# A four-stage transformer block on one core: where values are normalised, which engine scales, and which engine sums

## Chip, core and metric

One Trainium2 chip, one of its cores. The metric is device time in microseconds (us) of one execution, from host inputs laid out in HBM to the result in HBM; lower is better. The engines of the core are called TensorE (PE in the rows), VectorE (DVE), ScalarE (ACT), GpSimd (POOL) and SyncE (SP). All data are 32-bit floats.

## What is computed

The input `x` is 4 x 512 tokens of 128 numbers, with a context of 4 x 154 vectors of 96. Four stages each add to `x`:

```python
x = x + tanh(g_xattn[0]) * L0_xattn(layernorm(x), ctx)   # stage a: 8 heads of 64
x = x + tanh(g_ffn[0])   * L0_ffn(layernorm(x))          # stage b
x = x + tanh(g_xattn[1]) * L1_xattn(layernorm(x), ctx)   # stage c: 16 heads of 8
x = x + tanh(g_ffn[1])   * L1_ffn(layernorm(x))          # stage d

# stage c, and a likewise: q, k, v by head
attn = softmax(q @ k.T * scale + mask)     # 154 columns per head
out  = concat(attn @ v) @ Wo

# stage b: each token attends over its own 16 heads, then 8 gated experts
h    = rmsnorm(y);  q = h @ Wq + bq;  k, v = split((h @ Wdown + bdown) @ Wup + bup)
y    = y + softmax(q k / sqrt(8)) v @ Wo + bo
h2   = rmsnorm(y);  gate = softmax(h2 @ Wg + bg)
out  = y + sum_e gate[e] * (h2 @ We[e])

# stage d: product keys, 8 heads, the 16 best of 32 x 32 sums
h    = gelu(xn @ table_down[best]) * softmax(scores[best])
out  = sum(h * table_up[best])
```

## The kernel before

**Folding.** A first block (up to about 100 us) loads the weights and multiplies those that meet anyway. For each of the 4 batches it makes `G` (queries against keys, so that a score is one matmul of the normed tile) and `VW` (values times the output matrix, 128 columns per chunk of 128 of the 1232 = 8 x 154 probability columns). TensorE writes into PSUM, VectorE copies `VW` out, ScalarE copies `G`.

**Tiles and stages.** The 2048 tokens are 16 tiles of 128 rows, held in SBUF as `xs`; `x_of(t)` is tile t. Attention work comes in units of 8 heads: unit 0 is stage a, units 1 and 2 are stage c (`U_OF`). A unit is: `scores` (three PSUM banks, 154 columns per head), `unit_max` on VectorE, `exps` on ScalarE (eight exponentials, each with a row sum), `unit_rec` (reciprocal, VectorE), `norm` (GpSimd multiplies all 1232 probabilities of each row by it), `turn_prob` (10 transposes in three groups on TensorE, through bank 7), `prob_out` (ScalarE copies them to `prob_t`), `values` (10 chunks times `VW`, bank 7), `unit_res` (VectorE adds to the tile).

Stage b: `moments`, `mean_var`, `var_eps` (VectorE), a power of -0.5 on GpSimd (`rsqrt_var`), `normed`, a second mean square from the first (`b_moments2`, `b_pow2`), transpose `turn("b")`, `b_tqkv`, `b_qkv`. The attention over 16 heads is made of GpSimd products (`b_qk`, `b_av`, 1024 elements each, two halves) and VectorE sums (`b_sum_qk`, `b_sum_av`), with `b_largest`, `b_shift`, `b_aexp` (ScalarE), `b_sum`, `b_norm` between. Then `b_tavt`, `b_tatt` (output matrix), `b_x2`, `b_sq`, `b_mean_square`, `b_pow3`, the transposed x2, `b_tgate`, `b_logits`, `b_gexp`, `b_gates`. The eight experts are two matmuls of 512 columns into bank 3 (`b_ty`), and `b_experts` on VectorE: each of 8 results is multiplied by its gate and added, even ones into `x2`, odd ones into `odd`; `b_both` adds the two (L1186), `b_res` adds to the tile.

Stage d: normed with a second power (`d_moments2`, `d_pow2`, `d_scale`), one matmul for all key scores (`d_tsim`), `d_sim`, the 16 best per head by three passes of `d_top`, exponentials, candidates (`d_cands`), three passes of `d_ctop`, `d_zsum`, `d_zinv`, `d_floor`, `d_over`. For each of 8 heads GpSimd multiplies a 32 x 32 grid (`d_sums`, L593, `NSUM` = 2 buffers) and VectorE keeps what is at least `floor` (`d_mask`, L1311: one instruction that reads `sums` twice, `NEXP` = 2 buffers); TensorE transposes and adds the grids (`d_weights`, L886, 8 matmuls per head). `d_ht`, `d_gelu`, `d_gw`, `d_out_`, `d_fin` and a store of the tile close it.

**Order.** Every engine has one queue, written by hand as `body(i)`: 22 passes (`TILES + DEPTH`, `DEPTH` = 6), and in each pass the steps of several tiles, as `b_x2(i - 3)`. An instruction starts when those ahead of it on its engine are out and the steps that it waits for are done. `LINES` gives each step its place on a semaphore. `SHARED` lists who uses the PSUM banks 3, 4, 7, the three score banks and the probability buffers, in order: `vacated` waits for the user before. A line such as L513 or L593 is that of a helper which all tiles share.

Of the kernel before, what the change touches and what calls it, by code (L numbers as in the profile page):

```python
# [32 lines left out]
BELOW = 1.0 - 2.0 ** -21  # L33

# [31 lines left out]
def flamingo_kernel(nc, d_x, d_ctx_t, d_mask, d_rows, d_cols, d_wk0, d_wqt0, d_wvt0, d_wout0, d_f_wq, d_f_wdt, d_f_wup, d_f_bd, d_f_wo, d_f_wg, d_f_we, d_wk1, d_wqt1, d_wv1, d_wo1, d_pk_wq, d_pk_keys, d_pk_down, d_pk_up, d_out):  # L66
    es = ExitStack()
    with es:
# [11 lines left out]
        VW = sb("VW", [P, BATCH, 3, CHUNKS * D])  # L80
# [23 lines left out]
        with ExitStack() as tmp:  # L104
# [17 lines left out]
            wo1 = scratch("wo1", [P, D])  # L122
# [111 lines left out]
            def _(dve):  # L234
# [18 lines left out]
                dve.tensor_scalar(wqkv[:, D:3 * D], ps[:, 0, 0:2 * D], g1, None, ALU.mult).then_inc(V("wdu"), 1)  # L253
                dve.tensor_tensor(bqkv[:, D:3 * D], ps[:, 0, 2 * D:4 * D], row("bup"), ALU.add).then_inc(V("bkv"), 1)
# [31 lines left out]
            def _(pe):  # L286
                pe.wait_ge(fold_in, 16 * NF)
                pe.matmul(ps[:, 0, 0:2 * D], f_wdt[:, :], f_wup[:, :], start=True, stop=True)
# [17 lines left out]
                def products(b):  # L306
# [93 lines left out]
        floor = sb("floor", [P, PH])  # L400
        zsum = sb("zsum", [P, PH])
        zinv = sb("zinv", [P, PH])
        NSUM, NEXP = 2, 2
# [1055 lines left out]
```

## Time and profile before

| | us |
|---|---|
| median of 3 runs | 1106.1 |
| lowest and highest run | 1091.4, 1119.6 |
| the profiled execution, its time | 1099.7 |
| the profiled execution, its span | 1098.0 |
| first store of a tile, last store | 299.9, 1096.1 |

The span runs from the first to the last instruction; what is left of the time lies around it. The granted TensorE clock is 1.00 at 2.4 GHz, 0.50 at 1.2 GHz; its mean over this execution is 0.85. In the rows, `out<-in` names what is written and read, `x8` is a count, and `<-` names who ended the wait ahead of an instruction.

### The profile page before, as it was taken

Reading aid. Unit: us, or ns where it says so; the run is one execution under the profiler, and the core shown is the slowest. Engines: PE = TensorE matmul, PEld = TensorE weight load, DVE = VectorE, ACT = ScalarE, POOL = GpSimd, SP = SyncE. Lnnn points to the kernel's source line nnn. Section 1 sums busy time; section 2 is a strip of 40 time slices with the busy share of each in tenths; the row PEclk is TensorE's granted clock in tenths of the full one; section 3 lists DMA queues with packets and bytes.
Section 4 is the critical chain, followed back from the end, with each engine's and each line's share of the span. In section 5 each row is a group of like instructions: output and inputs, shape, how many; then the busy total and the mean of one; then the engine's idle time right before and its main releaser. Section 6 shows DMA issues by size and latency. Waiting matters only on the chain.

```text
span 1098.0 us, 14995 instructions
## 1 busy us (share of the span) xinstructions
PE 805.2 (73%) x4332; PEld 586.0 (53%) x4332; DVE 824.9 (75%) x2914; ACT 367.0 (33%) x1239; POOL 643.2 (59%) x363
## 2 busy tenths in 40 slices
PE   5997557776887877777776868586867777776745
PEld 5996324354555555555555555455554646463635
DVE  1644244587979898979797888888887899877775
ACT  0222123343334343433433343343342525232310
POOL 0000335277776767676768585848485868675635
PEclk9998556788869798989698989889897989887967
DMA  6000000000000000000000000000000000000000
GB/s 192 7 13 1 0 0 1 1 0 1 4 1 1 3 1 3 1 3 1 3 1 3 1 3 1 3 1 3 1 4 0 3 1 4 1 3 1 4 0 5
DMA packets 5538, 7.74 MB, mean 7 GB/s; under 512 B 944, under 2 KB 4400, under 8 KB 5264
## 3 DMA queue, kind: packets, MB, share of 16 engines
q10 hardware_dynamic: 1584, 3.83, 1.1%
q1 hardware_dynamic: 3872, 2.95, 1.1%
q8 instruction: 35, 0.57, 0.2%
q14 instruction: 47, 0.39, 0.1%
HBM read 5.73 MB, written 1.05 MB: 6 GB/s over the span
## 4 chain that ended last, share of the span: by engine, by line
PE 27%; POOL 24%; DVE 17%; issue 15%; ACT 7%; DVEq 0%; POOLq 0%
POOL sums L593 8%; PE ps L886 6%; PE ps L775 5%; POOL prod L577 5%; PE ps L793 4%; POOL prob_even L551 4%; POOL prod L564 4%; ACT prob_even L646 2%; PE ps L898 2%; DVE best L1206 2%; PE ps L856 2%; DVE wexp L1311 2%; ACT prob_t L659 2%; POOL prob_odd L551 2%; DVE rest L1208 2%
## 5 line engine op out<-in xcount | busy, mean ns | idle before, releaser
L593 POOL TENSOR_TENSOR sums<-sim 128x1024 f32<-128x1024 f32 x128 | 264.4, 2068 | 101.4 <-DVE wexp L1311 79.2
L1311 DVE SCALAR_TENSOR_TENSOR wexp<-sums,floor 128x1024 f32<-128x1024 f32 x128 | 202.6, 1595 | 35.6 <-PE ps L886 32.0
L659 ACT ACTIVATE prob_t<-ps 128x512 f32<-128x512 f32 x144 | 75.9, 527 | 314.3 <-PE ps L793 314.3
L886 PE MATMUL ps<-ident,wexp 128*128 128x128 f32 x1024 | 164.1, 315 | 22.2 <-DVE wexp L1311 22.1
L886 PEld LDWEIGHTS ps<-ident,wexp 128*128 128x128 f32 x1024 | 145.0, 167 | 35.9 <-DVE wexp L1311 24.9
L793 PE MATMUL ps<-ident,prob_even 128*128 128x128 f32 x320 | 71.5, 352 | 73.7 <-POOL prob_even L551 27.8
L808 PE MATMUL ps<-VW,prob_t 128*128 128x128 f32 x960 | 123.1, 286 | 2.2 <-ACT prob_t L659 2.2
L808 PEld LDWEIGHTS ps<-VW,prob_t 128*128 128x128 f32 x960 | 116.9, 200 | 5.5 <-ACT prob_t L659 3.5
L564 POOL TENSOR_TENSOR prod<-qkv 128x1024 f32<-128x1024 f32 x32 | 87.1, 2742 | 49.4 <-DVE qkv L1055 49.4
L775 PE MATMUL ps<-G,xt_c 128*128 128x462 f32 (+1 forms) x192 | 97.6, 592 | 10.5 <-ACT prob_odd L646 9.5
L793 PEld LDWEIGHTS ps<-ident,prob_even 128*128 128x128 f32 x320 | 47.1, 178 | 108.3 <-POOL prob_even L551 65.5
L646 ACT ACTIVATE prob_even<-ps,nmax 128x154 f32<-128x154 f32 x256 | 95.4, 407 | 7.5 <-DVE nmax L1028 7.5
L577 POOL TENSOR_TENSOR prod<-att,qkv 128x1024 f32<-128x1024 f32 x32 | 89.8, 2826 | 3.5 <-ACT att L686 3.5
L551 POOL TENSOR_TENSOR prob_even<-prob_even,rinv 128x1232 f32<-128x1232 f32 x32 | 78.6, 2456 | 20.2 <-DVE rinv L1036 20.2
L1026 DVE TENSOR_REDUCE nmax<-ps 128x6 f32<-128x924 f32 x48 | 53.5, 1114 | 39.4 <-PE ps L779 30.1
L513 POOL TENSOR_TENSOR rs_a<-var_a,half 128x1 f32<-128x1 f32 x16 | 8.8, 550 | 123.5 <-DVE var_a L972 123.2
L856 PE MATMUL ps<-we,av_t 128*128 128x512 f32 x64 | 47.6, 835 | 35.3 <-DVE sq L1178 34.5
L551 POOL TENSOR_TENSOR prob_odd<-prob_odd,rinv 128x1232 f32<-128x1232 f32 x16 | 35.9, 2244 | 59.1 <-DVE rinv L1036 59.1
L646 ACT ACTIVATION_READ_ACCUMULATOR prob_even<-ps,nmax 128x1 f32 x256 | 57.5, 225 | 0.0
L898 PE MATMUL ps<-up,gel 128*128 128x128 f32 x256 | 43.0, 337 | 10.3 <-DVE gel L1321 10.3
L1077 DVE TENSOR_REDUCE av<-prod 128x64 f32<-128x1024 f32 x32 | 38.8, 1211 | 15.4 <-POOL prod L577 15.4
L646 ACT ACTIVATE prob_odd<-ps,nmax 128x154 f32<-128x154 f32 x128 | 47.7, 405 | 6.8 <-DVE nmax L1028 6.8
(181 smaller groups left out, 1524.1 us busy)
## 6 DMA issues: line engine op xcount, KB each, us to landing
xs<-in_x ACTq DMA_DIRECT2D x1, 1024.0 KB, 12.7
out_x<-xs SPq DMA_DIRECT2D x16, 64.0 KB, 1.5
cbuf<-in_ctx_t SPq DMA_DIRECT2D x4, 153.8 KB, 2.4
pk_wq<-in_pk_wq SPq DMA_DIRECT2D x1, 512.0 KB, 6.2
we<-in_f_we ACTq DMA_DIRECT2D x1, 512.0 KB, 8.6
down<-in_pk_down ACTq DMA_DIRECT2D x1, 512.0 KB, 9.8
up<-in_pk_up ACTq DMA_DIRECT2D x1, 512.0 KB, 11.1
row_sb<-in_rows SPq DMA_DIRECT2D x1, 326.0 KB, 8.3
```

Of the source, the lines that this page charges most:

```text
L551: pool.tensor_tensor(pr, pr, rinv[:, u, :].unsqueeze(2).to_broadcast([P, UNIT, CTX]), ALU.mult)\
L564: pool.tensor_tensor(prod[:, k, :].rearrange("p (h g d) -> p h g d", g=FH, d=FD), q.unsqueeze(2).to_broadcast([P, n, FH, FD]), kk.unsqueez ...
L577: pool.tensor_tensor(prod[:, k, :].rearrange("p (h d g) -> p h d g", g=FH, d=FD), att[:, k * n:(k + 1) * n, :].unsqueeze(2).to_broadcast([ ...
L593: pool.tensor_tensor(sums[:, h % NSUM, :, :], sim[:, h, :].unsqueeze(2).to_broadcast([P, KEYS, KEYS]), sim[:, PH + h, :].unsqueeze(1).to_b ...
L646: ins = act.activation(prob[u][:, h * CTX:(h + 1) * CTX], ps[:, h // 3, (h % 3) * CTX:(h % 3 + 1) * CTX], ACT.Exp, bias=nmax[:, u, h:h + 1 ...
L659: act.activation(prob_t[:, 4 * r:4 * r + n, :], ps[:, BANK7, 0:n * P].rearrange("p (c n) -> p c n", n=P), ACT.Copy).then_inc(done(f"u{u}_a ...
L775: mm = pe.matmul(ps[:, k, 0:n], xt[s][:, :], rhs, start=True, stop=(s == "a"))
L793: mm = pe.transpose(ps[0:n, BANK7, (c % 4) * P:(c % 4 + 1) * P], prob[u][:, c * P:c * P + n], ident[:, :])
L808: mm = pe.matmul(ps[:, BANK7, 0:D], prob_t[0:n, c, :], rhs, start=(c == 0 and u != 0), stop=(c == CHUNKS - 1))
L856: pe.matmul(ps[:, BANK3, :], x2_t[:, :], we[:, r * BANK:(r + 1) * BANK], start=True, stop=True)\
L886: mm = pe.matmul(ps[:, WBANK + c // 4, (c % 4) * P:(c % 4 + 1) * P], wexp[:, h % NEXP, c * P:(c + 1) * P], ident[:, :], is_transpose=True, ...
L1311: dve.scalar_tensor_tensor(out=wexp[:, h % NEXP, :], in0=e, scalar=floor[:, h:h + 1], in1=e, op0=ALU.is_ge, op1=ALU.mult).then_inc(done(f" ...
```

## The change

1. Units 1 and 2 keep their probabilities unnormalised. `turn_prob` waits for the exponentials alone, `VC` holds the plain values of the second attention (64 = 8 x 8 columns per chunk, folded by a matmul with a piece of the identity), and `unit_on` on VectorE multiplies the 128 x 64 result by the reciprocals into `av_c`. New steps: `turn_oc` (transpose, TensorE), `oc_out` (copy, ScalarE), `values_out` (times `wo1`, TensorE), `c_res` (VectorE) in place of two residual additions. Unit 0 is as before.
2. `normed` is made by ScalarE, as Identity(rs * x + nb), where `neg_mean` (VectorE) makes nb = -rs * mean. Stage b needs a second such tile (`b_resid`, `xr_b`) for its residual.
3. One power per norm: the layer norm followed by an rms norm becomes one factor. For stage b the power takes two columns (`var` 2 wide). `b_moments2`, `d_moments2`, `b_pow2`, `d_pow2`, `d_scale` are gone; `b_qkv` is a plain addition.
4. `b_ratio` makes one number on VectorE, ScalarE makes the gates (`b_gates`) and scales the eight expert results into `y_g` (`b_scaled`, two sets of four); `b_tsum` on TensorE adds x2 and the eight by nine products with the identity; `b_res` reads that sum from PSUM. `b_experts` and `b_both` are gone.
5. The folded weights of stage b put the values apart from the keys, so that `b_qk` and `b_av` read consecutive columns.
6. `NSUM` 2 to 3, `NEXP` 2 to 4, `DEPTH` 6 to 5, a step `nfloor` behind `floor` that no step in use reads (`d_mask_act` is defined and not called), and every engine's body in a new order, with new lists for the shared banks.

```diff
-        VW = sb("VW", [P, BATCH, 3, CHUNKS * D])
+        VW = sb("VW", [P, BATCH, CHUNKS * D])
+        VC = sb("VC", [P, BATCH, 2, CHUNKS * VN])
...
+                                mm = pe.matmul(ps[0:n, 5 + c // 8, (c % 8) * VN:(c % 8 + 1) * VN], v_flat[:, at:at + n],
+                                               ident[:, (u - 1) * VN:u * VN], start=True, stop=True)
...
-        NSUM, NEXP = 2, 2
+        NSUM, NEXP = 3, 4
...
         @block.gpsimd
-                v = qkv[:, D:3 * D].rearrange("p (g e) -> p e g", e=2 * FD)[:, FD:2 * FD, :]
+                v = qkv[:, 2 * D:3 * D].rearrange("p (d g) -> p d g", g=FH)
...
             def body(i):
+                d_sums(3, i - 5)
+                b_av(0, i - 3)
+                b_av(1, i - 3)
+                d_sums(4, i - 5)
+                norm(0, i - 2)
+                d_sums(5, i - 5)
+                rsqrt_var("d", i - 4)
+                b_pow3(i - 3)
                 d_sums(6, i - 5)
                 d_sums(7, i - 5)
                 rsqrt_var("a", i - 1)
-                norm(1, i - 3)
                 rsqrt_var("b", i - 2)
-                b_pow2(i - 2)
+                rsqrt_var("c", i - 3)
                 b_qk(0, i - 2)
                 b_qk(1, i - 2)
-                norm(2, i - 3)
                 d_sums(0, i - 4)
...
         @block.scalar
+            def normed(s, t):
+                wait(act, f"{s}_nb", t)
+                wait(act, f"{s}_txt", t - 1)
+                act.activation(xn[s][:, :], x_of(t), ACT.Identity, bias=nb[s][:, 0:1], scale=rs[s][:, 0:1])\
+                    .then_inc(done(f"{s}_xn"), 1)
...
+            def b_scaled(r, t):
+                wait(act, f"b_ty{r}", t)
+                wait(act, "b_gates", t)
+                if r == 0:
+                    wait(act, "b_tsum", t - 1)
+                for e in range(4 * r, 4 * r + 4):
+                    ins = act.activation(y_g[:, e, :], ps[:, BANK3, (e % 4) * D:(e % 4 + 1) * D], ACT.Copy,
+                                         scale=gate[:, 2, e:e + 1])
+                ins.then_inc(done(f"b_y{r}"), 1)
...
             def body(i):
+                b_scaled(1, i - 2)
+                normed("b", i - 1)
+                turned("b", i - 1)
+                d_exps(i - 3)
+                normed("c", i - 2)
+                turned("c", i - 2)
+                b_resid(i - 1)
+                exps(1, i - 2)
                 prob_out(1, 0, i - 2)
+                normed("a", i)
                 prob_out(1, 1, i - 2)
                 turned("a", i)
                 prob_out(1, 2, i - 2)
+                exps(2, i - 2)
                 b_aexp(i - 1)
                 prob_out(2, 0, i - 2)
                 prob_out(2, 1, i - 2)
                 prob_out(2, 2, i - 2)
                 exps(0, i)
                 d_gelu(i - 3)
+                oc_out(i - 2)
                 b_aavt(i - 1)
                 b_sq(i - 1)
+                prob_out(0, 0, i)
                 b_ax2t(i - 1)
                 prob_out(0, 1, i)
                 prob_out(0, 2, i)
+                normed("d", i - 2)
+                b_gexp(i - 1)
                 turned("d", i - 2)
+                b_gates(i - 1)
+                b_scaled(0, i - 1)
                 d_sim(i - 2)
...
         @block.tensor
+            def b_tsum(t):
+                vacated(pe, "b_tsum", t)
+                pe.matmul(ps[:, BANK3, 0:D], ident[:, :], x2[:, :], start=True, stop=False)
+                wait(pe, "b_y0", t)
+                wait(pe, "b_y1", t)
+                for e in range(EXPERTS):
+                    mm = pe.matmul(ps[:, BANK3, 0:D], ident[:, :], y_g[:, e, :], start=False, stop=(e == EXPERTS - 1))
+                mm.then_inc(done("b_tsum"), 1)
```

The new body of TensorE, in order: `d_weights(5, i-5)`, `b_tsum(i-3)`, `turn b`, `b_tqkv(i-2)`, `d_weights(6)`, `turn c(i-3)`, `scores(1, i-3)`, `d_weights(7)`, `turn_prob(1,0)`, `scores(2, i-3)`, `turn_prob(1,1)`, `turn a(i-1)`, `turn_prob(1,2)`, `d_out_(i-5)`, `values(1)`, `turn_prob(2,0)`, `d_weights(0, i-4)`, `scores(0, i-1)`, `turn_prob(2,1)`, `d_ht(0)`, `turn_prob(2,2)`, `d_ht(1)`, `values(2)`, `turn_oc(i-3)`, `b_tavt(i-2)`, `values_out(i-3)`, `b_tatt`, `d_weights(1)`, `turn_prob(0,0)`, `b_tx2t`, `turn_prob(0,1)`, `b_tgate`, `d_weights(2)`, `turn_prob(0,2)`, `b_ty(0)`, `turn d(i-3)`, `values(0, i-1)`, `d_weights(3)`, `d_tsim(i-3)`, `b_ty(1)`, `d_weights(4)`.

VectorE's new body begins with `d_mask(1, i-4)` and ends with `d_over(i-3)`, `d_gw(i-4)`, `neg_mean("a")`, `b_sum_qk`, `unit_rec(1)`, `unit_max(2, i-2)`, `d_mask(0, i-3)`; `b_res(i-2)` stands in its middle, behind `d_top(1, i-3)`, and `neg_mean("c", i-2)` behind `d_top(2, i-3)`.

## Rows read from the trace of the kernel before

**Rows 1.** The page: busy us, share of the span and instructions of each engine

```profile
PE 805.2 (73%) x4332; PEld 586.0 (53%) x4332; DVE 824.9 (75%) x2914; ACT 367.0 (33%) x1239; POOL 643.2 (59%) x363
```

**Rows 2.** Stretches of one turn: busy us (instructions) by engine, clock, DMA share, GB/s

```profile
480.30:537.35 57.05, 43.99 (x232) 31.02 (x232) 48.43 (x180) 21.49 (x75) 40.48 (x23) 0.86 0.01 2
...
sum 285.14, PE 214.91 PEld 151.46 DVE 244.71 ACT 107.43 POOL 204.62; mean PE 42.98 PEld 30.29 DVE 48.94 ACT 21.49 POOL 40.92
```

**Rows 3.** Single lines: duration ns min/median/max, first and last start in us, shapes

```profile
L593 POOL TENSOR_TENSOR sums<-sim x128: 1901/1912/2892, 237.8 to 1085.7; 128x1024 f32<-128x1024 f32 x128
...
L1311 DVE SCALAR_TENSOR_TENSOR wexp<-sums,floor x128: 1269/1284/3272, 247.3 to 1088.6; 128x1024 f32<-128x1024 f32 x128
...
L1289 DVE SCALAR_TENSOR_TENSOR floor<-cbest,zinv x16: 334/1502/1923, 242.3 to 1065.5; 128x8 f32<-128x8 f32 x16
...
L1186 DVE TENSOR_TENSOR x<-x,sq x16: 292/1178/1367, 156.5 to 997.0; 128x128 f32<-128x128 f32 x16
...
L564 POOL TENSOR_TENSOR prod<-qkv x32: 2329/2352/3343, 130.7 to 969.1; 128x1024 f32<-128x1024 f32 x32
...
L577 POOL TENSOR_TENSOR prod<-att,qkv x32: 2783/2827/2853, 138.0 to 978.7; 128x1024 f32<-128x1024 f32 x32
```

**Rows 4.** Time line of VectorE: start us, us, line, operation, wait before it

```profile
481.76 2.44 DVE L1311 SCALAR_TENSOR_TENSOR wexp<-sums,floor 128x1024 f32<-128x1024 f32 x1
...
485.27 1.37 DVE L1186 TENSOR_TENSOR x<-x,sq 128x128 f32<-128x128 f32 x1
...
493.46 1.12 DVE L1026 TENSOR_REDUCE nmax<-ps 128x6 f32<-128x924 f32 x1 [0.43 <-PE ps L779]
```

**Rows 5.** Time line of GpSimd in the same turn

```profile
480.88 2.24 POOL L551 TENSOR_TENSOR prob_even<-prob_even,rinv 128x1232 f32<-128x1232 f32 x1
483.08 1.52 POOL L513 TENSOR_TENSOR d_sc<-d_sc,half 128x1 f32<-128x1 f32 x1
484.58 1.91 POOL L593 TENSOR_TENSOR sums<-sim 128x1024 f32<-128x1024 f32 x1
```

**Rows 6.** Groups of one turn (480.3 to 537.35): busy us, mean ns, idle before, releasers

```profile
L593 POOL TENSOR_TENSOR sums<-sim 128x1024 f32<-128x1024 f32 x9 | 18.3, 2030 | 4.6 <-DVE wexp L1311 4.2 <-DVE sim L1300 0.4
...
L1261 DVE TENSOR_TENSOR cand<-best 128x64 f32<-128x64 f32 (+5 forms) x7 | 1.0, 210 | 0.0
```

**Rows 7.** The same view of VectorE: its long waits

```profile
L1178 DVE SCALAR_TENSOR_TENSOR x<-ps,gate,x 128x128 f32<-128x128 f32 x5 | 1.7, 343 | 2.6 <-PE ps L856 2.6
...
L1126 DVE TENSOR_TENSOR x<-xn_b,ps 128x128 f32<-128x128 f32 x1 | 0.3, 286 | 2.6 <-PE ps L833 2.6
```

**Rows 8.** Groups of the whole span

```profile
L984 DVE TENSOR_SCALAR xn_d<-xs,mv_d,d_sc 128x128 f32<-128x128 f32 x16 | 11.7, 730 | 0.6
...
L984 DVE TENSOR_SCALAR xn_c<-xs,mv_c,rs_c 128x128 f32<-128x128 f32 x16 | 5.5, 346 | 5.0 <-POOL rs_c L513 4.0
...
L208 ACT ACTIVATE row_sb<-ps,tg 128x154 f32<-128x154 f32 x4 | 1.5, 376 | 0.0
```

**Rows 9.** Time line of TensorE

```profile
543.05 1.91 PE L886 MATMUL ps<-ident,wexp 128*128 128x128 f32 x8
...
546.09 1.04 PE L886 MATMUL ps<-ident,wexp 128*128 128x128 f32 x8
...
547.07 0.94 PE L775 MATMUL ps<-G,xt_c 128*128 128x462 f32 x2
...
550.23 0.30 PE L779 MATMUL ps<-far_row,ones_bf 1*128 1x308 bf16 x1
...
568.05 2.40 PE L808 MATMUL ps<-VW,prob_t 128*128 128x128 f32 x20
```

**Rows 10.** Time line of ScalarE: first exponential and last sum of one unit's eight

```profile
552.63 0.38 ACT L646 ACTIVATE prob_odd<-ps,nmax 128x154 f32<-128x154 f32 x1
...
555.45 0.25 ACT L646 ACTIVATION_READ_ACCUMULATOR prob_odd<-ps,nmax 128x1 f32 x1
```

**Rows 11.** Time line of VectorE while the weights are folded

```profile
92.31 1.23 DVE L274 COPY VW<-ps 128x1024 f32<-128x1024 f32 x1
```

More of the change, by code:

```diff
@@ L950, in moments @@
                     return
-                before = {"b": "u0_res", "c": "b_res", "d": "u2_res"}
+                before = {"b": "u0_res", "c": "b_res", "d": "c_res"}
                 if s in before:
@@ L1190, in b_res @@
                     return
-                wait(dve, "b_both", t)
-                dve.scalar_tensor_tensor(out=x_of(t), in0=x2[:, :], scalar=tg[:, 2:3], in1=x_of(t), op0=ALU.mult,
-                                         op1=ALU.add).then_inc(done("b_res"), 1)
+                wait(dve, "b_tsum", t)
+                dve.scalar_tensor_tensor(out=x_of(t), in0=ps[:, BANK3, 0:D], scalar=tg[:, 2:3], in1=x_of(t),
+                                         op0=ALU.mult, op1=ALU.add).then_inc(done("b_res"), 1)
             def d_top(part, t):
@@ L1291, in d_floor @@
                     .then_inc(done("d_flr"), 1)
+                wait(dve, "d_flr", t)
+                dve.tensor_scalar(nfloor[:, :], floor[:, :], -1.0, None, ALU.mult).then_inc(done("d_nfl"), 1)
             def d_over(t):
@@ new lines, in body @@
+                unit_rec(2, i - 3)
+                moments("a", i)
+                unit_max(0, i - 1)
+                b_sum_inv(i - 2)
+                b_sum_av(0, i - 2)
+                d_mask(3, i - 4)
+                unit_on(2, i - 3)
+                b_sum_av(1, i - 2)
+                unit_rec(0, i - 1)
+                b_norm(i - 2)
+                c_res(i - 3)
+                moments("d", i - 3)
+                b_x2(i - 2)
+                mean_var("d", i - 3)
+                var_eps("d", i - 3)
@@ new lines, in body @@
+                b_mean_square(i - 2)
+                b_logits(i - 2)
+                neg_mean("d", i - 3)
+                mean_var("a", i)
+                d_mask(4, i - 4)
+                d_mask(5, i - 4)
+                b_ratio(i - 2)
+                unit_res(i - 1)
+                moments("b", i - 1)
+                var_eps("a", i)
+                mean_var("b", i - 1)
+                var_eps("b", i - 1)
+                d_mask(6, i - 4)
+                d_top(0, i - 3)
+                neg_mean("b", i - 1)
@@ new lines, in body @@
+                d_top(1, i - 3)
+                b_res(i - 2)
+                moments("c", i - 2)
+                d_most(i - 3)
+                mean_var("c", i - 2)
+                d_shift(0, i - 3)
+                var_eps("c", i - 2)
+                d_top(2, i - 3)
+                neg_mean("c", i - 2)
+                d_shift(1, i - 3)
+                d_mask(7, i - 4)
+                d_cands(i - 3)
+                b_qkv(i - 1)
+                d_ctop(0, i - 3)
+                d_ctop(1, i - 3)
@@ L1399, in _ @@
+                unit_max(1, i - 2)
+                d_ctop(2, i - 3)
+                d_zsum(i - 3)
+                d_zinv(i - 3)
+                d_floor(i - 3)
+                d_over(i - 3)
+                d_gw(i - 4)
+                neg_mean("a", i)
+                b_sum_qk(0, i - 1)
+                b_sum_qk(1, i - 1)
+                unit_rec(1, i - 2)
+                unit_max(2, i - 2)
+                d_mask(0, i - 3)
             bodies(dve, body)
```

430 lines of the change are left out of this document (193 added, 237 removed), and 17 rows, old and new, of tables (LINES, SHARED).

## Prediction

> **What bounds the kernel now.** I read the page first. No engine is full: VectorE is busy 75% of the span, TensorE 73%, GpSimd 59%, ScalarE 33% [rows 1]. So this is a loop of queues that wait for each other, and the time of one turn of the loop is what counts. The view of stretches, cut at one turn of 57.05 us, gives VectorE 48.9 us busy in the mean, GpSimd 40.9, TensorE 43.0 at a granted clock of 0.86 in the turn shown, ScalarE 21.5 [rows 2]. The instruction of L1186 runs once a tile, from 156.5 to 997.0 us: 840.5 / 15 = 56.0 us per tile [rows 3]. The span is thus 100.5 us of weight folding, 56 us until the first L1186, 15 turns of 56.0, and 101 us from the last one to the end.
>
> Next the durations as minimum, median and maximum. A GpSimd product of `sums` takes 1.91 us, at most 2.89; the VectorE comparison behind it takes 1.28, at most 3.27; `floor`, of 8 elements, takes 0.33 or 1.50; the L1186 sum 0.29 or 1.18 [rows 3]. The two time lines say why: L1311 began at 481.76 while GpSimd normalised until 483.12, and ended 1.1 us behind that; the one-column power queued next took 1.52 us, not 0.55, for the L1311 was in front of it; L1186 at 485.27 ended only when the `sums` product had [rows 4, 5]. GpSimd and a VectorE instruction with two SBUF inputs exclude each other. That is a resource of its own, and I sum its demand per tile, each at its undisturbed price. GpSimd: 8 x 1.91 + 2 x 2.35 + 2 x 2.83 + 3 x 2.24 [rows 5] + 7 x 0.55 = 36.2 us. VectorE: 8 x 1.28 = 10.3, 1.0 for the seven candidate products [rows 6], and, as an estimate by their sizes against these, 3.1 for the two shifts, `sim` by `zinv`, `att`, `av`, `floor` and L1186. Together 50.6 of 56.0 us.
>
> **What the change does to that resource.** Two of three probability normalisations go (4.5 us); each second power goes (seven powers to five, 1.1); the L1186 sum goes (0.3). The `b_av` product reads its values from consecutive addresses; it costs 2.83 now, and its sisters with shorter strides 2.35 and 1.91 [rows 3]: between 1.91 and 2.83 I take 2.35, the nearest pattern, 1.0 us less for two. Demand falls by 6.9, to 43.7; 56.0 - 6.9 = 49.1 us per tile if this alone sets the turn. The third buffer of `sums` and the four of `wexp` lower no demand; they let GpSimd run past the 4.2 us that it waited for L1311 in a turn [rows 6], which hides behind the ring below.
>
> **VectorE, line by line.** From 48.9 us busy go: eight expert steps of 0.26, their distance when they run without a gap (2.1); L1186 with its wait (1.4); four normed tiles (1.0); five small steps of the second moments and the scale (1.1); gates to ratio (0.2); two residuals (0.4); the stretched part of `floor` (1.1), since `d_floor` moves from where GpSimd multiplies to the line ahead of `d_over`, on which GpSimd's next product waits. That is 7.3. Added: four negative means at 0.15, a second epsilon 0.12, `nfloor` 0.15 (nothing reads it; `d_mask_act` is never called), two 64-column `unit_on` at 0.25, `c_res` 0.2: 1.6. Left: 43.2 us.
>
> **ScalarE** takes five 128-column Identity steps with scale and bias in a column, nine scaled copies, one `av_ct` copy. A copy of 154 columns with a column scale took 0.376 [rows 8], an exponential with a column bias 0.38 [rows 10]; I take 0.43 for two columns and 0.28 as the distance of scaled copies, bounds 0.28 and 0.48. 5 x 0.43 + 8 x 0.28 + 0.3 + 0.28 = 5.0 us: 21.5 becomes 26.5 of about 51. It is not a bound by sum, only by where it sits in the queue: `normed` waits for a negative mean, and behind it stand `turned`, the exponentials and the table load, which TensorE and VectorE wait for.
> The Trainium skill ("ScalarE: Activation LUTs", What ACT_TABLE_LOAD costs) says that each pointer operand adds about 93 ns, so that moving a norm off VectorE lengthens it. By it an Identity here would be 0.48 us, an estimate, and the sum 0.25 us larger per tile; the 0.376 agrees.
>
> **TensorE.** At the full rate 20 matmuls of L808 take 2.4 us, a transposed 128 x 1024 (8 matmuls) 1.04; at the half rate 1.91 [rows 9]. Added: 18 matmuls of 128 columns for `b_tsum` (2.1 us), the `av_c` transpose (0.3), `av_ct` by `wo1` (0.45). The values of units 1 and 2 go from 128 to 64 columns: between no gain, if the weight load sets their distance, and half of 2.4 each; I take 0.4 each. Net +2.1: 45 of about 51 us, no bound by sum while the clock stays as it is, but the closest one.
>
> **The path through the new queues.** What returns on itself is: `b_res` of tile t, its c stage (two units), then behind it on ScalarE `b_aexp` of tile t+1, its b stage, its experts, its `b_res`. Bare, at the full clock: moments, power, negative mean, Identity, transpose and copy 2.5; scores 3.4 (547.07 to 550.53) [rows 9], maxima 1.12 and a smaller one, 1.5 [rows 4], exponentials 3.1 [rows 10], and 0.5 of transposes ahead of the second unit, which repeats them: 16.5; `b_aexp`, two products, last sum, norm 7.0; transpose to logits 3.3; table load, gates, two sets of four scaled copies with an expert matmul between, nine sums, `b_res` 8.6. Sum 37.9. In front of its links stand, by the new bodies: d_top's last pass and a shift ahead of `neg_mean("c")` 1.9; a mask and `sums` in the shared resource ahead of the products 1.5; the Gelu table load and Gelus ahead of `b_aavt` 2.4; values(0), d_weights(3) and d_tsim ahead of `b_ty(1)` 4.1; d_weights(4) and (5) ahead of `b_tsum` 1.7. Total 49.5. The three probability normalisations and second powers were links of the old ring; they are off it.
> VectorE's stalls along it: before, 2.6 for the second expert matmul, 2.6 for x2 [rows 7] and smaller ones, 8.1 in all. After, the first is gone from VectorE, and `c_res` waits behind ScalarE's Gelus (1.7), logits 1.5, the ratio 1.5, the second maximum 0.9, others 1.5: 7.1. 43.2 + 7.1 = 50.3.
>
> The three roads give 49.1, 49.5 and 50.3. All but the last take TensorE at its full rate; the ring has about 20 us of TensorE, and at a clock of 0.86 to 0.92 some 8 to 14% is missing: +1.6 to +2.8. I take **51.5** us per tile.
>
> **The rest.** Folding: the copies of `vw1` and `vw2` shrink from 1280 to 640 columns; by 1.23 for 1024 [rows 11] some 0.7 less, eight times 5.4, of which 4 on the path: 96.5. To the first L1186's place (now `b_res`): one power less, 55. Tail: two normalisations 4.5 and a power with its steps 1.7 less, the two hops to `c_res` 1.5 more: 96.
> 96.5 + 55 + 15 x 51.5 (772.5) + 96 = 1020 span; the profiled execution's time is 1.7 above its span (1099.7 to 1098.0): **1021.7**, taken as 1021. It is compared with 1099.7; the median of the runs, 1106.1, is 0.6% above that. 2% is about what the measurement can tell, with runs from 1091 to 1120.
>
> **Rivals.**
> A, as forecast, turns of 49.5 to 53.5: 992 to 1052. 0.62.
> B, TensorE's queue sets the turn: more matmuls in the ring, with stretches at the half rate as at 543.05 [rows 9]. With a third of its 20 us at half rate, +3 over A: 54.5, 1067. For: 43.0 busy already. Against: the ring is shorter, so it stands idle less. 0.14.
> C, the shared resource frees more than I count: VectorE's one-input steps take part in it too. For: `xn_d` took 0.73 and the same step `xn_c` 0.35 [rows 8]; four such go to ScalarE, 1.3 us less demand. 49.1 - 1.3 = 47.8 and the clock stays full: 966. 0.13.
> The Trainium skill ("GPSIMD Engine Reference", Specifications) says that contention comes with VectorE instructions in a two-port mode or with two SBUF inputs. By it the 1.3 us count; the `xn_d` row agrees.
> D, slower: `b_res` used to be one queue's work and is now passed ScalarE, TensorE, ScalarE, TensorE, VectorE. If ScalarE holds `b_scaled(1)` behind work of another tile and half of the ring's TensorE time runs at 1.2 GHz (+10), the turn is 49.5 + 10 = 59.5: 1141. It is slower than before from a turn of 56.7 up, and by over 2% from 58.2. 0.06.
> E, no change: the ring is as long as before, 56.0: only folding and tail gain, 1089. 0.05.
>
> Chances: faster by over 2% A, B, C 0.89; within 2% E 0.05; slower D 0.06. Range: C's end near 970 and B's near 1065, which leaves out D, E and the outer halves of B and C; the likeliest's own is 992 to 1052.
>
> **What would show it.** Per tile: GpSimd about 30 to 33 us busy, `b_av` under 2.5, TensorE about 45, ScalarE 26, VectorE 43, the once-a-tile step every 51.5 us. `floor` at 0.35. Wrong if turns stay at 56 though GpSimd fell to 32 (then the ring, not the resource, bound it), or if the granted clock falls under 0.8.

## The result, and the profile of the changed kernel

The changed kernel takes 1161.5 us in the median of four runs (1160.8 to 1163.4), the kernel before beside it 1103.8 (1091.4 to 1119.6): a ratio of 1.057, 95% interval 1.047 to 1.066. It is slower, and the forecast of 1021 was wrong in its sign. The ratios here leave out executions more than 1.5% above the fastest of the same kernel, so they can differ from the ratios of the medians.

The page of the changed kernel, busy time by engine, granted clock in 40 slices, and shares of the chain that ended last:

```profile
PE 910.2 (79%) x4668; PEld 674.4 (58%) x4668; DVE 702.6 (61%) x2740; ACT 446.8 (39%) x1479; POOL 527.6 (46%) x299
...
PEclk9998576658787968778796978786978796878777
...
PE 52%; ACT 14%; DVE 13%; issue 9%; POOL 3%; DVEq 0%; ACTq 0%; POOLq 0%
```

Against [rows 1], VectorE and GpSimd have less to do and ScalarE more (by 80 us), as the change says. TensorE is busier by 105 us, where the forecast added 2.1 us a tile, and the chain is TensorE's for half of the span. In the page of the kernel before it was not:

```profile
PE 27%; POOL 24%; DVE 17%; issue 15%; ACT 7%; DVEq 0%; POOLq 0%
```

Three turns of the changed kernel, the stretches that answer to [rows 2]:

```profile
507.15:568.48 61.33, 49.93 (x253) 36.50 (x254) 40.47 (x168) 26.44 (x91) 32.74 (x19) 0.81 0.01 2
...
sum 187.07, PE 151.70 PEld 111.35 DVE 120.83 ACT 80.62 POOL 99.47; mean PE 50.57 PEld 37.12 DVE 40.28 ACT 26.87 POOL 33.16
```

The three take 62.4 us in the mean, the five of [rows 2] 57.0, though VectorE has 8.7 us less to do in one and GpSimd 7.8 less. The single lines, in the form of [rows 3]:

```profile
L609 POOL TENSOR_TENSOR sums<-sim x128: 1902/1912/2955, 235.6 to 1144.3; 128x1024 f32<-128x1024 f32 x128
...
L1367 DVE SCALAR_TENSOR_TENSOR floor<-cbest,zinv x16: 166/167/168, 234.9 to 1125.5; 128x8 f32<-128x8 f32 x16
...
L593 POOL TENSOR_TENSOR prod<-att,qkv x32: 2325/2348/2875, 141.2 to 1047.1; 128x1024 f32<-128x1024 f32 x32
...
L1269 DVE SCALAR_TENSOR_TENSOR xs<-ps,tg,xs x16: 336/341/352, 164.8 to 1067.6; 128x128 f32<-128x128 f32 x16
...
L961 PE MATMUL ps<-we,av_t x64: 591/592/1061, 153.7 to 1063.2; 128*128 128x512 f32 x64
```

`floor` is no longer stretched, and `b_av` takes the 2.35 us that I took. L1269 is `b_res`, once a tile: (1067.6 - 164.8) / 15 = 60.2 us. So the loss is in the turns: 15 x (60.2 - 56.0) = 63 us; the first `b_res` is 8 us later than the first L1186 of [rows 3], and what follows the last is 10 shorter. The last row has two prices for one matmul entry, 0.59 and 1.06 us. Those are the two clock levels.

Where they fall is in the time line of TensorE, over one turn:

```profile
505.20 0.30 PE L907 MATMUL ps<-ident,av_c 128*128 128x128 f32 x1 [0.90 <-DVE av_c L1143]
507.15 0.30 PE L929 MATMUL ps<-ident,av 128*128 128x128 f32 x1 [1.65 <-ACT gel L710]
...
509.19 1.91 PE L1003 MATMUL ps<-ident,wexp 128*128 128x128 f32 x8
...
520.81 1.04 PE L1003 MATMUL ps<-ident,wexp 128*128 128x128 f32 x8
...
532.03 0.33 PE L847 MATMUL ps<-ident,xn_c 128*128 128x128 f32 x1 [1.45 <-ACT xn_c L647]
532.73 1.04 PE L861 MATMUL ps<-G,xt_c 128*128 128x462 f32 x2 [0.36 <-ACT xt_c L666]
...
536.22 1.09 PE L1003 MATMUL ps<-ident,wexp 128*128 128x128 f32 x8
540.99 0.66 PE L879 MATMUL ps<-ident,prob_odd 128*128 128x128 f32 x4 [3.68 <-ACT prob_odd L677]
...
543.21 1.91 PE L861 MATMUL ps<-G,xt_c 128*128 128x462 f32 x2
...
550.42 3.62 PE L1015 MATMUL ps<-up,gel 128*128 128x128 f32 x16
```

and in stretches of 4 us (TensorE busy, count, granted clock):

```profile
504.00:508.00 4.00, 1.32 (x8) 0.97 0.00 0
508.00:512.00 4.00, 4.00 (x17) 0.50 0.00 0
...
536.00:540.00 4.00, 1.31 (x10) 1.00 0.00 2
...
544.00:548.00 4.00, 4.00 (x10) 0.50 0.00 0
```

TensorE waits in several places of a turn, and behind two of them the clock falls: behind the 0.90 and 1.65 us around `turn_oc` and `b_tavt`, and behind the 3.68 us for the exponentials of unit 1 in `turn_prob(1, 0)`. There it goes from 2.4 to 1.2 GHz for 10 us or more, and all that stands there, the scores of unit 2 among it (543.21 against 532.73), takes nearly twice as long. Behind the 1.45 us ahead of the transpose of c (532.03) it did not fall in this turn, so which wait brings a fall is read from the rows and not foretold by them.

The kernel before has the hole of the Gelus too, with the half rate behind it, but hardly that of the exponentials:

```profile
528.61 0.30 PE L825 MATMUL ps<-ident,av 128*128 128x128 f32 x1 [1.91 <-ACT gel L679]
...
535.39 1.91 PE L856 MATMUL ps<-we,av_t 128*128 128x512 f32 x2
...
555.85 1.01 PE L775 MATMUL ps<-G,xt_c 128*128 128x462 f32 x2 [0.55 <-ACT prob_odd L646]
```

In its order, `d_tsim`, `d_weights(4)` and `values(0)` stand between `scores(1)` and the next step that waits for the exponentials of unit 1, `scores(2)`, and that wait is 0.55 us. In the new order only `d_weights(7)` stands ahead of the next such step, `turn_prob(1, 0)`. The hole of 3.68 us is new.

### The profile page after: what moved, and what is told of

It reads as the page before. It is cut to its first block, busy times and chain, and to the rows that moved or that the text cites. A ratio compares the mean times of both kernels' runs of the same rounds, so it can differ in the third digit from the quotient of the medians.

```text
span 1159.0 us, 15763 instructions
## 1 busy us (share of the span) xinstructions
PE 910.2 (79%) x4668; PEld 674.4 (58%) x4668; DVE 702.6 (61%) x2740; ACT 446.8 (39%) x1479; POOL 527.6 (46%) x299
## 4 chain that ended last, share of the span: by engine, by line
PE 52%; ACT 14%; DVE 13%; issue 9%; POOL 3%; DVEq 0%; ACTq 0%; POOLq 0%
PE ps L861 13%; PE ps L879 8%; PE ps L1003 7%; PE ps L897 4%; PE ps L1015 4%; ACT prob_odd L677 4%; PE ps L894 4%; ACT prob_even L677 3%; DVE rest L1285 3%; PE ps L865 3%; DVE best L1287 2%; DVE best L1283 2%; ACT prob_t L690 2%; PE ps L961 2%; DVE wexp L1391 1%
## 5 line engine op out<-in xcount | busy, mean ns | idle before, releaser
L609 POOL TENSOR_TENSOR sums<-sim 128x1024 f32<-128x1024 f32 x128 | 280.0, 2200 | 162.3 <-DVE wexp L1391 103.7
L861 PE MATMUL ps<-G,xt_c 128*128 128x462 f32 (+1 forms) x192 | 127.2, 755 | 5.9 <-ACT xt_c L666 5.9
L580 POOL TENSOR_TENSOR prod<-qkv 128x1024 f32<-128x1024 f32 x32 | 74.2, 2338 | 60.1 <-DVE qkv L1161 60.1
L879 PE MATMUL ps<-ident,prob_odd 128*128 128x128 f32 (+1 forms) x160 | 40.7, 389 | 64.8 <-ACT prob_odd L677 58.3
L897 PE MATMUL ps<-VC,prob_t 128*128 128x64 f32 (+1 forms) x640 | 89.1, 303 | 1.7 <-ACT prob_t L690 1.7
L897 PEld LDWEIGHTS ps<-VC,prob_t 128*128 128x128 f32 (+1 forms) x640 | 88.7, 223 | 2.6 <-ACT prob_t L690 2.6
L879 PEld LDWEIGHTS ps<-ident,prob_odd 128*128 128x128 f32 (+1 forms) x160 | 23.2, 186 | 77.8 <-ACT prob_odd L677 62.6
L567 POOL TENSOR_TENSOR prob_even<-prob_even,rinv 128x1232 f32<-128x1232 f32 x16 | 35.9, 2242 | 56.3 <-DVE rinv L1127 45.1
L1015 PE MATMUL ps<-up,gel 128*128 128x128 f32 x256 | 54.7, 403 | 6.3 <-DVE gel L1401 6.3
L1015 PEld LDWEIGHTS ps<-up,gel 128*128 128x128 f32 x256 | 53.3, 316 | 7.4 <-DVE gel L1401 7.1
```

What stands on the lines that cost most here:

```text
L580: pool.tensor_tensor(prod[:, k, :].rearrange("p (h g d) -> p h g d", g=FH, d=FD), q.unsqueeze(2).to_broadcast([P, n, FH, FD]), kk.unsqueez ...
L609: pool.tensor_tensor(sums[:, h % NSUM, :, :], sim[:, h, :].unsqueeze(2).to_broadcast([P, KEYS, KEYS]), sim[:, PH + h, :].unsqueeze(1).to_b ...
L861: mm = pe.matmul(ps[:, k, 0:n], xt[s][:, :], rhs, start=True, stop=(s == "a"))
L879: mm = pe.transpose(ps[0:n, BANK7, (c % 4) * P:(c % 4 + 1) * P], prob[u][:, c * P:c * P + n], ident[:, :])
L897: mm = pe.matmul(ps[:, BANK7, 0:VN], prob_t[0:n, c, :], VC[0:n, b, u - 1, c * VN:(c + 1) * VN], start=(c == 0), stop=(c == CHUNKS - 1))
L1015: mm = pe.matmul(ps[:, BANK4, 0:D], gel[:, c, :], up[:, c, :], start=(c == 0), stop=(c == GRID // P - 1))
```

## Experiments

The theory to be tested: the turn is lost to stretches at 1.2 GHz behind two holes in TensorE's queue. To test it, TensorE was given matmuls of a zero tile in those places. They add zero to the bank that `d_weights` is accumulating in, and depend on nothing that is late. Clock and turn in the table are read from one profiled execution each: the clock of the stretch 300 to 900 us, and the mean distance of the once-a-tile step (L1186 or `b_res`) in turns 5 to 11. The ratio is to the kernel before on the same chip.

| kernel | us, median | ratio, 95% interval | clock 300 to 900 | turn, us |
|---|---|---|---|---|
| before | 1102 to 1112 | 1 | 0.88 | 56.2 |
| changed | 1161.5 | 1.057 (1.047 to 1.066) | 0.80 | 61.4 |
| a_warm | 1057.4 | 0.958 (0.952 to 0.963) | 0.96 | 53.1 |
| b_warm | 1090.7 | 0.989 (0.982 to 0.995) | 0.93 | 55.6 |
| b_nonorm | 1111.2 | none, runs 1084.5 to 1118.1 | 0.90 | 56.6 |
| a_order | 1105.7 | 1.003 (0.999 to 1.006) | 0.86 | 56.3 |
| a_w_exp | 1078.1 | 0.971 (0.960 to 0.982) | 0.92 | 54.6 |
| a_w_gel | 1127.7 | 1.016 (1.004 to 1.028) | 0.83 | 59.0 |
| a_w_busy | 1181.1 | 1.064 (1.052 to 1.076) | 0.85 | 61.8 |
| a_ord_warm | 1037.1 | 0.935 (0.927 to 0.943) | 1.00 | 51.6 |
| a_tsum2 | 1059.1 | 0.966 (0.955 to 0.977) | 0.93 | 53.7 |
| a_pool2 | 1090.7 | 0.994 (0.989 to 1.000) | 0.93 | 55.5 |
| b_topcut | 1081.3 | 0.986 (0.977 to 0.996) | 0.91 | 55.0 |
| a_pool2w | 1053.9 | 0.960 (0.951 to 0.969) | 0.99 | 52.7 |

**a_warm**: the changed kernel with 17 such matmuls per turn ahead of the waits.

```diff
+            def warm(n, t):
...
+                for k in range(n):
+                    pe.matmul(ps[:, WBANK, 0:P], zeros[:, :], ident[:, :], start=False, stop=False,
+                              skip_group_check=True)
...
                 d_weights(6, i - 5)
+                warm(3, i - 5)
                 turn("c", i - 3)
                 scores(1, i - 3)
+                warm(10, i - 5)
                 d_weights(7, i - 5)
...
                 turn_oc(i - 3)
+                warm(4, i - 4)
                 b_tavt(i - 2)
```

> The changed kernel with TensorE matmuls of a zero tile (added into the PSUM bank that it is accumulating in, so nothing changes in the result) put where its queue stood still: 3 ahead of the transpose of c, 10 ahead of d_weights(7), 4 ahead of b_tavt, some 4 us of work per tile at the full rate. Clock theory (the queue's holes bring the half rate, and the half rate is the loss): mean clock from 0.80 to over 0.92, a turn of 61.4 us falls to 51 to 53, time 1020 to 1060. Hop theory (the ring of hops through ScalarE, TensorE and VectorE sets the turn whatever the clock): time 1140 or more. Load theory (too much work on TensorE): 4 us more per tile make it slower, 1180 to 1220.

1161.5 became 1057.4: more work for the busiest engine took 104 us away. The turn fell by 8.3 us and the clock rose to 0.96. The load and hop theories, which wanted 1140 us or more, are out.

**b_warm**: the same in the kernel before, 16 matmuls in four of its holes.

```diff
                 turn_prob(1, 0, i - 3)
+                warm(3, i - 5)
...
                 d_weights(6, i - 5)
+                warm(4, i - 5)
...
                 b_ty(0, i - 2)
+                warm(5, i - 4)
                 b_ty(1, i - 2)
+                warm(4, i - 4)
```

> The kernel before with the same zero matmuls in the holes of its own order: 5 ahead of the second expert matmul, 4 ahead of turn_prob(0,0), 3 ahead of turn(b), 4 ahead of turn_prob(1,2). If the ring of before is GpSimd's and the shared port's, as the prediction had it, a full clock gives little: 1070 to 1105. If the half-rate time (325 us of its span) is a loss there too: 1030 to 1060.

The clock went up from 0.88 to 0.93, but the turn gains only 0.6 us, and 1090.7 lies in the range of the shared resource. TensorE was 27% of the chain of before, so its clock weighs less there. But the four places leave out the hole of the Gelus ahead of `b_tavt`: in this kernel's time line the wait there is 1.17 us at 581.94, and the clock is 0.50 from 584 to 590. So b_warm does not show what the full clock is worth in the kernel before.

**b_nonorm** takes GpSimd work out of the kernel before, to see whether the shared resource of GpSimd and VectorE set its turn, as my first step said.

```diff
-                pr = prob[u][:, :].rearrange("p (h m) -> p h m", m=CTX)
...
+                n = CTX if u == 0 else 1
+                pr = prob[u][:, :].rearrange("p (h m) -> p h m", m=CTX)[:, :, 0:n]
```

> The kernel before with the normalisations of units 1 and 2 cut to 8 of 1232 columns (the rest of the probabilities stays unnormalised). Port account of the prediction: 2 x 1.9 us less per tile off GpSimd, 3.8 of 56.0 us per turn: 1035 to 1050. If another ring sets the turn, under half of that: 1080 to 1100.

The kernel leaves out nearly all of two normalisations, and GpSimd is busy some 3.2 us less per turn (389.8 of 600 us in 56.6 against 426.9 in 56.2). The turn of the profiled execution did not fall (56.6 against 56.2). The times scatter (1108.0 to 1118.1 in three runs, 1084.5 in the fourth). The fastest run is 10 us under the fastest of before beside it (1094.5), so a gain of that size is not excluded; the 57 us that the account of the shared resource asked for (15 x 3.8) is. The time line of GpSimd in this kernel shows what became of the freed time:

```profile
568.74 0.21 POOL L552 TENSOR_TENSOR prob_odd<-prob_odd,rinv 128x8 f32<-128x8 f32 x1 [3.63 <-DVE rinv L1037]
571.40 1.00 POOL L513 TENSOR_TENSOR rs_b<-var_b,half 128x1 f32<-128x1 f32 x1 [2.44 <-DVE var_b L973]
...
578.03 5.62 POOL L565 TENSOR_TENSOR prod<-qkv 128x1024 f32<-128x1024 f32 x2 [3.18 <-DVE qkv L1056]
...
586.08 2.03 POOL L594 TENSOR_TENSOR sums<-sim 128x1024 f32<-128x1024 f32 x1 [2.25 <-DVE sim L1301]
```

GpSimd waits for VectorE at one step after another, so its own time alone did not set the turn. Its share of the chain would not have told this: it was 24% before and is 29% here.

```profile
POOL 29%; PE 25%; issue 20%; DVE 12%; ACT 5%; POOLq 0%; DVEq 0%; ACTq 0%
```

**a_order**: no added work; two steps of the changed kernel move into the hole of the exponentials.

```diff
-                d_weights(5, i - 5)
                 b_tsum(i - 3)
...
-                d_weights(6, i - 5)
                 turn("c", i - 3)
                 scores(1, i - 3)
+                d_weights(5, i - 5)
+                d_weights(6, i - 5)
                 d_weights(7, i - 5)
```

> The changed kernel with two steps of one queue moved: d_weights(5) and d_weights(6) of TensorE go behind scores(1), into the 3.7 us hole ahead of turn_prob(1,0), from ahead of b_tsum and of the transpose of c. Nothing else. Clock theory: the hole shrinks to 1.9 us, the half-rate stretch behind it goes in part, clock 0.84 or more, time 1080 to 1120. Hop theory: the ring is shorter by the 1.8 us moved, 27 us in all: 1130 to 1140. Load theory: no change.

That alone takes 56 us off and ends level with the kernel before. It is more than twice the 27 us that the moved work itself is worth on the ring. Its time line of TensorE also shows why it gave no more:

```profile
585.70 0.66 PE L879 MATMUL ps<-ident,prob_odd 128*128 128x128 f32 x4 [0.91 <-ACT prob_odd L677]
586.19 0.94 PE L861 MATMUL ps<-G,xt_c 128*128 128x462 f32 x2
...
630.46 0.33 PE L847 MATMUL ps<-ident,xn_c 128*128 128x128 f32 x1 [2.31 <-ACT xn_c L647]
631.16 1.91 PE L861 MATMUL ps<-G,xt_c 128*128 128x462 f32 x2 [0.37 <-ACT xt_c L666]
```

The wait for unit 1's exponentials is 0.91 instead of 3.68 us, and the scores of unit 2 behind it run at the full rate. But the cover is missing ahead of `turn("c")`: the wait there grew from 1.45 to 2.31, and in that turn the half rate sits on the scores of unit 1.

**a_w_exp**, **a_w_gel** and **a_w_busy** put the matmuls in one place each: only `warm(10, i - 5)` ahead of `d_weights(7)`; only `warm(4, i - 4)` ahead of `b_tavt`; and, as the control, all 17 where TensorE has work queued anyway.

```diff
                 turn("d", i - 3)
+                warm(17, i - 4)
                 values(0, i - 1)
```

> The changed kernel with the zero matmuls in one hole only: 10 ahead of d_weights(7), where TensorE waits 3.7 us for the exponentials of unit 1. Clock theory: of the two half-rate stretches of a turn the one behind this hole (13.7 us) goes, the other stays: clock about 0.85, time 1090 to 1120. Any theory in which the filling itself, not its place, matters: the same as the run with all three places, 1057.

> The changed kernel with the zero matmuls only ahead of b_tavt (4 of them), where TensorE waits 1.65 us for the Gelus. Clock theory: the half-rate stretch behind this hole (10.2 us a turn) goes, the other stays: time 1115 to 1145. If only the longest hole counts: no change, 1155 to 1165.

> Control: the changed kernel with the same 17 zero matmuls per tile in one heap ahead of values(0), where TensorE's queue is full anyway. Clock theory: the holes stay, so the half-rate time stays, and some 4 us of work are on the ring's path: 1200 to 1240. If more TensorE activity as such brings the full rate, wherever it stands: under 1110.

Of a_warm's 8.3 us per turn the hole of the exponentials is worth 6.8 and that of `b_tavt` 2.4; the two overlap by nearly 1. The run with the hole of the exponentials filled, 1078.1, came out better than the 1090 to 1120 expected. The control has the same matmuls and gains nothing (a turn of 61.8 against 61.4, 1181.1 us against 1161.5), though it met neither range: it lost 20 us and not the 40 to 80 of the clock theory. Its clock rose to 0.85 and its turn did not shorten, so the mean clock by itself says little. What counts is whether the hole is filled.

**a_ord_warm** joins both: the moved steps, `warm(8, i - 5)` ahead of `turn("c")`, `warm(2, i - 5)` ahead of `d_weights(7)`, `warm(5, i - 4)` ahead of `b_tavt`.

> The changed kernel with both: d_weights(5) and (6) moved behind scores(1), and zero matmuls where that order still stands still (8 ahead of the transpose of c, 5 ahead of b_tavt, 2 ahead of d_weights(7)). Clock theory: nearly the full rate in the steady turns, turn 50.5 to 52, time 1015 to 1045. Hop theory: no better than the moved steps alone, 1100.

1037.1 us, the fastest of all: 6.5% under the kernel before, 10.7% under the changed one. The stretch 300 to 900 us of this kernel (busy us of PE, PEld, DVE, ACT, POOL, then the clock):

```profile
300.00:900.00 600.00, 508.74 (x3316) 388.98 (x3315) 478.16 (x1944) 310.36 (x1054) 380.88 (x210) 1.00 0.01 3
```

and the shares of its chain:

```profile
PE 47%; DVE 16%; ACT 15%; issue 10%; POOL 3%; DVEq 0%; ACTq 0%; POOLq 0%
```

The turn is 51.6 us, against 51.5 in my forecast. TensorE is still 47% of the chain.

**a_tsum2** asks the opposite: take TensorE work away from the fastest kernel. The sum over experts takes 2 of 8.

```diff
-                for e in range(EXPERTS):
+                for e in (0, EXPERTS - 1):
```

> The fastest version so far (moved steps and zero matmuls, 1037 us, turn 51.6 us) with b_tsum adding only two of the eight scaled expert results: 12 matmuls of 128 columns, 1.3 us per tile, leave TensorE. If TensorE's queue is on the ring at the full clock, 15 x 1.3 = 20 us go: 1015 to 1022. If VectorE or ScalarE hold that part of the turn: under 8 us.

With six matmuls fewer per tile (12 in the record, where each counts twice) it is 22 us slower than a_ord_warm, outside both expected ranges. (It ran on another chip, where the kernel before was no slower: 1108.9 against 1111.9.) TensorE's time line in a_ord_warm:

```profile
586.71 1.95 PE L974 MATMUL ps<-y_g,ident 128*128 128x128 f32 x16
589.84 0.30 PE L848 MATMUL ps<-ident,xn_b 128*128 128x128 f32 x1 [1.17 <-DVE xs L1283]
590.60 0.88 PE L922 MATMUL ps<-wqkv,xt_b 128*128 128x384 f32 x2 [0.46 <-ACT xt_b L667]
591.32 1.95 PE L1026 MATMUL ps<-ident,zeros 128*128 128x128 f32 x16
```

and in a_tsum2:

```profile
600.51 0.61 PE L974 MATMUL ps<-y_g,ident 128*128 128x128 f32 x4
603.64 0.45 PE L848 MATMUL ps<-ident,xn_b 128*128 128x128 f32 x1 [2.51 <-DVE xs L1283]
604.54 1.62 PE L922 MATMUL ps<-wqkv,xt_b 128*128 128x384 f32 x2 [0.46 <-ACT xt_b L667]
605.96 3.62 PE L1026 MATMUL ps<-ident,zeros 128*128 128x128 f32 x16
```

In both, the transpose of L848 starts 3.13 us behind the first of the sums. The sums were not what it waited for; VectorE's `b_res` (L1283 here) was, and in VectorE's time line of a_tsum2 that stands behind a pass of `d_top`:

```profile
600.57 0.09 DVE L1299 MATCH_VALUE_LOAD rest<-best,sim 128x8 f32 x1
...
603.06 0.17 DVE L1299 MATCH_REPLACE8 rest<-best,sim 128x32 f32<-128x32 f32 x1
603.15 0.34 DVE L1283 SCALAR_TENSOR_TENSOR xs<-ps,tg,xs 128x128 f32<-128x128 f32 x1
```

So the work taken away only widened the wait, from 1.17 to 2.51, and what follows runs at the half rate.

**a_pool2** puts GpSimd work back into the fastest kernel (four extra products of 616 columns per tile, results not used), and **a_pool2w** is a_pool2 with more zero matmuls: 10 and 8 for the 8 and 2.

```diff
                 rsqrt_var("c", i - 3)
+                norm_again(i - 3)
                 b_qk(0, i - 2)
                 b_qk(1, i - 2)
+                norm_again(i - 3)
```

> The same fastest version with GpSimd and the shared port loaded again by as much as the two normalisations took off: four products of 616 columns per tile (4.5 us, on data that nobody reads), two ahead of b_qk(0), two behind b_qk(1). Port account of the prediction: 43.7 + 4.5 = 48.2 us of 51.6 wanted, so the turn grows by 2 us or more: 1065 to 1100. Queue account (the ring is TensorE's, ScalarE's and VectorE's, GpSimd stands idle 40% of the turn): 1037 to 1047.

> The version with four extra GpSimd products per tile (1090.7 us, granted clock 0.93 in the steady part, turn 56.4 us) and eight more zero matmuls in the two holes that it left to TensorE: 8 ahead of d_weights(7) instead of 2, 10 ahead of the transpose of c instead of 8. If all that the extra products cost is the clock that they spoil: back to 1045 or less. If the full rate returns and the products still cost their port time, 2 to 3 us per turn: 1065 to 1080. If the clock stays at 0.93: 1090 or more, and nothing is told apart.

a_pool2 lost 3.9 us per turn, which read alone would be the price of the shared resource. With the clock back at 0.99, a_pool2w loses 1.1 for 4.7 us more of GpSimd per turn (426.3 of 600 us in 52.7 against 380.9 in 51.6). That lies between two of the expectations: it is more than nothing and less than the 2 to 3 us of the shared resource. The other 2.8 went when the matmuls came. The time line of TensorE in a_pool2 shows where they were:

```profile
572.33 0.66 PE L898 MATMUL ps<-ident,prob_odd 128*128 128x128 f32 x4 [2.20 <-ACT prob_odd L696]
...
574.33 1.91 PE L880 MATMUL ps<-G,xt_c 128*128 128x462 f32 x2
```

and the same place in a_ord_warm:

```profile
602.76 0.66 PE L880 MATMUL ps<-ident,prob_odd 128*128 128x128 f32 x4 [1.49 <-ACT prob_odd L678]
...
604.42 1.04 PE L862 MATMUL ps<-G,xt_c 128*128 128x462 f32 x2
```

A wait that is 0.7 us longer has the scores of unit 2 at the half rate behind it.

**b_topcut** takes VectorE work from the kernel before: 15 of 16 pairs of the kind just shown, in one pass of `d_top`, 2.35 us per tile.

```diff
-                        ins = dve.match_replace(rest[:, n, :], best[:, n, 0:8], sim[:, n, :], LOW)
+                        if n == 0:
+                            ins = dve.match_replace(rest[:, n, :], best[:, n, 0:8], sim[:, n, :], LOW)
```

> The kernel before with 15 of the 16 match-and-replace pairs of d_top's second pass left out (the second eight of the best are then wrong): 2.35 us less per tile on VectorE, none of it with two SBUF inputs and none on GpSimd. If the ring of before runs through VectorE's queue, as the untouched time without two normalisations suggests: 15 x 2.3 = 35 us less, 1065 to 1080. If the shared port was the bound, as the prediction had it: no change, within 10 us.

The median is 1081.3, just outside the 1065 to 1080 expected. By the ratio of 0.986 it gains 15 us, 0.9 a tile (interval 5 to 26 us); the turn of the profiled execution fell by 1.2. So something like half of a cut of 2.35 us in VectorE's queue reaches the time, while a cut of 3.2 us in GpSimd's did not show in the turn. The clock rose as well, from 0.88 to 0.91, so part of the gain may be the clock's.

## Why the prediction was wrong, step by step

**The step that failed: the clock allowance.** The sum took TensorE "at its full rate" and added "+1.6 to +2.8", from the 8 to 14% that was missing before. Two things were wrong in it. It carried the clock of the old order (0.88 in the steady part) to the new one, which has a new hole of 3.68 us (0.80). And it spread the half rate evenly, while it falls on the ring: at a clock of 0.80, 40% of the 61.4 us are at the half rate, 24.5 us, which can cost up to 12.3. Filling the holes in the same order gave back 8.3 us per turn (a_warm); with the two moved steps, which also shorten what stands on the ring, it is 61.4 - 51.6 = 9.8 (a_ord_warm). So a term put at 1.6 to 2.8 measured 8.3 to 9.8. My rival D had this size ("half of the ring's TensorE time runs at 1.2 GHz (+10)", a turn of 59.5), at a chance of 0.06. The place was another: D put the delay in ScalarE's queue behind `b_scaled(1)`, so that its size came out is luck in part: the rows show ScalarE's exponentials with too little behind them on TensorE. Rival B, with a third of the ring at the half rate, had the mechanism and a third of its price. The mark that I had set, "if the granted clock falls under 0.8", is met at 0.797.

**"The ring has about 20 us of TensorE."** Somewhat low: 47% of the chain at the full rate is 24 of 51.6 us (an estimate, for the share is that of the whole span). It was not what failed. Nor did I count the 2.6 us of `d_top` ahead of `b_res` that the rows of a_tsum2 show; the 1.9 that I had for such a pass stood at another link. Moving that pass was not tried.

**The bound before: not borne out.** I took the shared resource at 50.6 of 56.0 us for the limit. The exclusion is in [rows 3 to 5], but b_nonorm, without two normalisations, gained nothing in its turn and at most a fifth of the 57 us in its fastest run, while b_topcut gained. So VectorE's queue is on the old ring. GpSimd has 24% of its chain, so work of GpSimd lies there too, and what the ring was in full is not shown. A resource in use for 90% of the turn need not be what the turn waits for. The rule of the Trainium skill ("GPSIMD Engine Reference", Specifications) that VectorE instructions with two SBUF inputs contend with GpSimd is borne out by the stretched instructions of [rows 3]; what 4.7 us more of GpSimd work cost at a clock of 0.99 is a_pool2w's 1.1 us per turn.

**The costs of the parts: near.** VectorE 40.3 us per turn (forecast 43.2, so 2.9 too many), ScalarE 26.9 (26.5), GpSimd 33.2 (30 to 33), `b_av` 2.35 (2.35). TensorE was forecast at 45 and took 50.6 at the mixed rate; a_ord_warm, with its 15 zero matmuls, has 43.8 at the full one, so less than forecast. `floor` is 0.17, not 0.35: the least of before, 0.33, was not its undisturbed price. The grouped lines of the three turns show the Identity steps:

```profile
L647 ACT ACTIVATE xn_b<-xs,nb_b,rs_b 128x128 f32<-128x128 f32 x3 | 1.5, 493 | 1.1 <-DVE nb_b L1093 1.1
...
L769 ACT ACTIVATE y_g<-ps,gate 128x128 f32<-128x128 f32 x24 | 6.8, 368 | 1.0 <-PE ps L961 0.8
```

An Identity with two columns takes 0.48 to 0.49, where I took 0.43. The figure that the Trainium skill ("ScalarE: Activation LUTs", What ACT_TABLE_LOAD costs) leads to, 0.48, was the better one. Its agreement with the 0.376 of [rows 8] was looser than I wrote: for 154 columns and one column operand the same rule gives 0.41, an estimate.

**The turn: right at a clock that the kernel does not have.** 49.1 to 50.3 by three roads and 51.5 taken; a_ord_warm shows 51.6 at the clock 1.00. Folding and the first tile were 151.5 by forecast and 164.8 in fact, the tail 96 and 91. With the clock full in the steady part, the span of a_ord_warm is 1033.5 against the 1020 of the forecast.

**What the change is worth by itself.** This stays open. At nearly equal clocks, b_warm (0.93) takes 55.6 and a_w_exp (0.92) 54.6: 1.0 us per turn, where I had 4.5. Before at the full clock was never run, since b_warm leaves one of its holes, so how far 51.6 owes to the change and how far to a full clock and two moved steps is not told apart. That the 51.5 came out beside it is in part luck: the bound that it started from was not shown, and TensorE's ring time was too low.

**Still open.** Outside 300 to 900 us the fastest kernel still has its fill and drain at a mixed clock (0.93 over the whole span), which was not treated. How b_topcut's gain is split between VectorE's queue and the clock (0.88 to 0.91) was not tried. Nor was a matmul ahead of `b_tavt` in the kernel before. Why one wait has a fall of the clock behind it and another has not is open.

## What to carry to other kernels

In a loop of queues, a change that shortens the other engines can open holes in TensorE's queue. Here the hole of 3.7 us ahead of one link of the ring cost 6.8 us per turn, in matmuls at 1.2 GHz behind it, more than the 4.5 us that I had given to the whole change. So before predicting, walk TensorE's new order and ask at each wait what stands between the producer's start and the waiting step. If little does, move a step that is ready there (a_order, 56 us), or fill it with zero matmuls into a bank that is accumulating (a_warm, 104 us). And before calling a resource the bound because its demand nearly fills the turn, take work out of it alone and out of its rival alone. Its share of the chain does not settle it: GpSimd's was 24% here, and cutting its work did not shorten the turn.

## What the runs showed of the hardware that I had not expected

- Less work was slower: six matmuls fewer per tile, +22 us (a_tsum2 against a_ord_warm); 17 more per tile, -104 us (a_warm against the changed kernel).
- In the changed kernel 40% of the steady time ran at 1.2 GHz although TensorE was busy 82% of it (491.6 of 600 us). The busy share counts slow matmuls in full and so hides the loss: a_ord_warm, with more matmuls, is at 85%.
- Eight matmuls of 128 columns (16 in the record) took 1.95 us at the full rate and 3.62 at the half one (L1026); an entry of 512 columns 0.59 and 1.06.
- The same GpSimd work, some 4.5 us, cost 3.9 us per turn in one arrangement (a_pool2) and 1.1 (a_pool2w) in another that differs by eight zero matmuls.
